# A two-layer kernel on eight cores: small weight products moved from VectorE to ScalarE and GpSimd, and three outer products exchanged for lower bounds on VectorE

## The chip, the cores and the metric

The program runs on the 8 cores of one Trainium2 chip. Each core takes 2 of the 16 batches and exchanges nothing with the others. The metric is the device time in microseconds of the slowest core. A profiled execution also gives a trace with every instruction of each engine: TensorE (PE, with its weight loads PEld), VectorE (DVE), ScalarE (ACT), GpSimd (POOL) and the DMA queues.

## The reference

Two layers, each added to its input. The first is a graph attention with four rounds over 128 nodes, the second a gated state-space block over 128 steps with 16 states and 256 channels. Cut to what matters here:

```python
for t in range(4):                               # first layer
    x_joint = concat([x_loc, xc, pl * pc])       # pl, pc, q, k, v: linear maps
    edge = sum over i in 1..4 of where(adj == i, (q @ w1[i])[:, :, None] + (k @ w2[i])[:, None, :], 0)
    prob = softmax(where(adj > 0, leaky(edge), -9e15))
    x_ctx = linear(concat([xc, prob @ v]))
x = x + linear(concat([x_loc, x_ctx]))

xr, gate = split(x @ W_in.T);  xc = silu(conv(xr + t_emb))       # second layer
xn = layernorm(xc) * ln_g + ln_b
Bm, Cm, dt = split(xn @ W_xproj.T);  dt = tanh(dt @ W_dt.T + b_dt) * 0.01
Ad = 1 + dt * A;  Bd = Bm * min(norm(xn), 1)
h = clip(h * Ad + Bd * xn, -10, 10);  y = sum over states of C * h     # 128 steps in order
out = x + ((y + D * xn) * silu(gate)) @ W_out.T
```

## The kernel before, in words

All synchronisation is written by hand: each engine has one list of instructions that it runs in order, and waits on semaphores. Nothing is reordered, so whatever stands behind a waiting instruction on its engine waits too.

**Attention.** There are eight slots (four rounds by two batches, alternating). In slot n VectorE runs, in this order: `joint` (PP), the reciprocal of the softmax sums of slot n - 1 (rsum), the two sides of the scores (R and L), the weighted values (VT), the edge maximum (ES), the next context of slot n - 1 (XC, in the last round X1), the leaky step (EL), its row maximum (nmax), and then the entries of `folds`, small products that prepare weights of the second layer or constants. ScalarE runs the exponentials (EX), the probabilities (PR) and the turned probabilities (PT) of slot n - 1, then the values (U) of slot n. TensorE runs, per slot, the product for PP (`third_part`), the score rows, the kept part of the context of slot n - 1 (`kept_context`), the last score row behind PP, the values, the turn of PR of slot n - 1, the scores of slot n, the context of n - 1, the values, its own folds and the masks of slot n + 1.

The folds: WX is the projection weight (two copies, the second from PSUM), WXG is WX times the norm's gain, WXC is WXG less its mean, PB is the offset row, to which b_dt is added, and `last_bias` a constant that the last XC step adds. In the old kernel all of these are VectorE's, in slots 2 to 6. GpSimd meanwhile prepares sides and values for later slots, then the four products WIN4, and has nothing more until the first root of the norm.

**Scans.** The second layer's recurrence is cut into 16 units (`UNITS`), 8 for each batch (`UPB`), each of 4 groups with 16 states by 8 channels. For each unit u an outer product E = XN x B is made by VectorE, GpSimd or ScalarE (`e_engine`). ScalarE makes those of several adjacent units together, state by state, with a scale from memory: 16 instructions for each of the two runs in `ACT_RUNS`. TensorE's `upper(u)` sums E along time with TRI into one of four banks and adds the upper bound. What follows differs:

- For most units, ScalarE copies that sum to HI, TensorE's `lower(u)` subtracts twice the bound in the bank, and VectorE's scan takes low from PSUM and high from HI.
- For a unit in `LOWS`, VectorE itself adds the width of the bound (WIDTH) to the bank, writes HI, and scans with low from HI and high from PSUM. There is no copy by ScalarE and no `lower` by TensorE.

The scan is four `tensor_tensor_scan` of 128 steps, into V. GpSimd's `weigh(u)` multiplies V by CR into HI, and TensorE's `collect(u)` adds the parts up to y. `upper(u)` waits until the scan of unit u - 4 has freed its bank, and for E. For a unit on ScalarE it waits until all 16 instructions of that batch are done. `lower(u - 1)` stands behind `upper(u)` in TensorE's list, then what `side[u]` holds: skip parts, collects, projections.

The names and lines that matter: the page gives the line of a helper. L294 is `outer`, L299 `weighted`, L324 any product of TensorE, L426 the turn, L698, L701 and L704 VectorE's `tt`, `ts` and `stt`, L788 ES, L797 nmax, L801 rsum, L994 the scan, L1068 every activation of ScalarE, L1275 WIN4, L1285 the product XD for the skip part.

Of the kernel before, what the change touches and what calls it, by code (L numbers as in the profile page):

```python
# [48 lines left out]
MAGIC = 1597463007.0  # L49
ROOT_STEPS = 3  # L50
NV = 6
LOWS = (11, 13)
WARM = (8, 6, 2, 1, 4, 4)
ACT_RUNS = ((5, 8), (12, 16))
NBANKS = 4
STRIP = 32
STEPROWS = 2 * T_ITER
# [27 lines left out]
def build_program(nc, xT, adj, w128, mask, rows, ind, bits, small, w16, out):  # L85
    with ExitStack() as ctx:  # L86
# [118 lines left out]
        def w(name, a=0, b=None):  # L205
            lo, hi = AT[name]
            return W[:, lo + a:(lo + b if b is not None else hi)]

        def row(name, a=0, b=None):
            lo, hi = ROW_AT[name]  # L210
            return ROWS[:, lo + a:(lo + b if b is not None else hi)]
# [44 lines left out]
        def e_engine(u):  # L256

            if any(lo <= u < hi for lo, hi in ACT_RUNS):
                return "act"
            return "dve" if u in (0, 9, 10) else "pool"  # L260

        E_ORDER = {k: [u for u in range(UNITS) if e_engine(u) == k] for k in ("act", "pool", "dve")}

# [25 lines left out]
        def outer(e, u, first=0, groups=GU):  # L289

            b, g0 = u // UPB, u % UPB * GU + first
            x4 = XN[:, b, g0 * CG:(g0 + groups) * CG].rearrange("p (g o c) -> p g o c", o=1, c=CG).broadcast_to((P, groups, NST, CG))
            b4 = BT[:, b, 0:NST].rearrange("p (o n q) -> p o n q", o=1, q=1).broadcast_to((P, groups, NST, CG))
            return e.tensor_tensor(E[:, u, first * P:(first + groups) * P].rearrange("p (g n c) -> p g n c", n=NST, c=CG),  # L294
                                   x4, b4, ALU.mult)
# [26 lines left out]
        def _(pe):  # L322
# [264 lines left out]
            def lower(u):  # L587

                pe.wait_ge(s["hi_ready"], bounded_by_pe(u))
                mm(scan_bank(u), *bounds(u, 1), False, True, skip_group_check=True).then_inc(s["lo_product"], 1)  # L590
# [89 lines left out]
                    11: lambda: collects(4, 8), 13: lambda: [project_out(0, c) for c in range(OC)], 14: lambda: collects(8, 12)}  # L680
            for u in range(UNITS):
                upper(u)
                if u >= 2 and u - 1 not in LOWS:
                    lower(u - 1)
                if u in side:
                    side[u]()
            lower(UNITS - 1)
            collects(12, UNITS - 2)
            stay_warm(4, 2)
# [6 lines left out]
        def _(v):  # L696
            def tt(o, a, b, op):
                return nc.vector.tensor_tensor(o, a, b, op)  # L698

            def ts(o, a, s1, s2, op0, op1=None):  # L700
                return nc.vector.tensor_scalar(o, a, s1, s2, op0) if op1 is None else nc.vector.tensor_scalar(o, a, s1, s2, op0, op1)  # L701
# [106 lines left out]
                else:  # L808
                    stt(X1[:, b, PAD:], bank[C_BANK[b]][:, 0:S], last_bias[:], XT[:, b, :], ALU.add, ALU.add).then_inc(s["x1_ready"], 1)

            def last_constant():
                v.wait_ge(s["last_bias_product"], 1)
                tt(last_bias[:], bank[7][:, 320:321], w("bcb"), ALU.add).then_inc(s["last_bias_ready"], 1)

            def projection_weights():
                v.wait_ge(s["w6_loaded"], 16)
                nc.vector.tensor_copy(WX[:, :, 0:2 * NST], w("wxp").rearrange("p (c n) -> p c n", c=OC)).then_inc(s["wx_ready"], 1)
                v.wait_ge(s["dt_fold_product"], 1)
                nc.vector.tensor_copy(WX[:, :, 2 * NST:], bank[6][:, 256:256 + OC * NST].rearrange("p (c n) -> p c n", c=OC)).then_inc(s["wx_ready"], 1)

            def gained_weights():
                v.wait_ge(s["wx_ready"], 2)
                for c in range(OC):
                    ts(WXG[:, c, :], WX[:, c, :], w("lngc", c, c + 1), None, ALU.mult).then_inc(s["wxg_ready"], 1)

            def centred_weights():

# [2 lines left out]
                for c in range(OC):  # L830
                    stt(WXC[:, c, :], bank[6][:, 256:256 + 3 * NST], -1.0 / DI, WXG[:, c, :], ALU.mult, ALU.add).then_inc(s["wxc_ready"], 1)

            def offset():
                v.wait_ge(s["offset_product"], 1)
                v.wait_ge(s["last_bias_product"], 1)
                nc.vector.tensor_copy(PB[:], bank[7][:, 256:256 + 3 * NST]).then_inc(s["affine_ready"], 1)

            def step_bias():
                v.wait_ge(s["rows_loaded"], 16)
                v.wait_ge(s["affine_ready"], 1)  # L840
                tt(PB[:, 2 * NST:], PB[:, 2 * NST:], row("bdt"), ALU.add).then_inc(s["affine_ready"], 1)

            folds = {2: projection_weights, 4: centred_weights, 5: lambda: (offset(), last_constant())}
            v.wait_ge(s["mask_kept"], 1)
            for n in range(SLOTS):
                if n == 0:
                    v.wait_ge(s["adj_loaded"], 16)
                    masks(0)
                else:
                    joint(n)  # L850
                if n > 0:
                    inverse_sums(n - 1)
                both_sides(n)
                weighted_values(n)
                if n == 0:
                    masks(1)
                edges(n)
                if n > 0:
                    next_context(n - 1)
                leaky(n)  # L860
                row_maximum(n)
                if n in folds:
                    folds[n]()
                if n == 3:
                    gained_weights()
                if n == 6:
                    step_bias()

            def spread(b):
                v.wait_ge(s["xs_ready"], b + 1)  # L870
# [86 lines left out]
                v.wait_ge(s["xn_ready"], 1)  # L957
                outer(nc.vector, 0, i * GU // 2, GU // 2).then_inc(s["e_dve_ready"], 1)

            def outer_dve(u):  # L960
                v.wait_ge(s["bt_ready"], u // UPB + 1)
                v.wait_ge(s["xn_ready"], u // UPB + 1)
                outer(nc.vector, u).then_inc(s["e_dve_ready"], 1)

            def causal(b):
                v.wait_ge(s["mt_product"], b + 1)
                v.wait_ge(s["tri_ready"], b + 1)
# [75 lines left out]
            scan(4)  # L1043
            scan(5)
            scan(6)
            outer_dve(9)
            scan(7)
            causal(1)
            outer_dve(10)
            scan(8)  # L1050
            gate(0, 0)
            for u in range(UPB + 1, UNITS):
# [13 lines left out]
        def _(act):  # L1066
            def a_(o, i, f, bias=0.0, scale=1.0, **k):
                return nc.scalar.activation(o, i, f, bias=bias, scale=scale, **k)  # L1068
# [30 lines left out]
            def exponentials(n):  # L1099
                act.wait_ge(s["max_ready"], n + 1)  # L1100
                a_(EX[:, n, :], EL[:, n, :], ACT.Exp, bias=nmax[:, n:n + 1], accum_out=sums[:, n:n + 1]).then_inc(s["exp_ready"], 1)
# [14 lines left out]
            for n in range(SLOTS):  # L1116
                if n > 0:
                    exponentials(n - 1)
                    probabilities(n - 1)
                    keep_turned(n - 1)  # L1120
                keep_values(n)
                if n == 0:
                    act.wait_ge(s["xrows_product"], 1)
                    a_(XROWS[:].rearrange("p b t -> p (b t)"), bank[6][0:RROWS, 2 * P:4 * P], ACT.Copy).then_inc(s["xrows_kept"], 1)
                if n == B + 1:
                    act.wait_ge(s["final_fold_product"], 1)
                    a_(F1[:], bank[7][:, 256:384], ACT.Copy).then_inc(s["final_fold_ready"], 1)
                    a_(F2[:], bank[7][:, 384:512], ACT.Copy).then_inc(s["final_fold_ready"], 1)
                if n == 2:
                    act.wait_ge(s["rows_loaded"], 16)  # L1130
                    a_(nA[:, 0, :], row("alog"), ACT.Tanh).then_inc(s["alog_tanh"], 1)
            exponentials(SLOTS - 1)
            probabilities(SLOTS - 1)

# [45 lines left out]
            def upper(u):  # L1180
                act.wait_ge(s["hi_product"], u + 1)
                a_(HI[:, u, :], scan_bank(u), ACT.Copy).then_inc(s["hi_ready"], 1)
# [37 lines left out]
            second_part(1)  # L1220
            running_sums(1)
            upper(5)
            outer_states(1, 0, 2)
            upper(6)
            outer_states(1, 2, 2)
            upper(7)
            keep_rows(1)
            outer_states(1, 4, 2)
            upper(8)
            keep_weights(1)  # L1230
            outer_states(1, 6, 3)
            upper(9)
            outer_states(1, 9, 3)
            upper(10)
            outer_states(1, 12, 4)
            for u in range(11, UNITS):
                if u not in LOWS:
                    upper(u)
# [2 lines left out]
        def _(pool):  # L1241
# [31 lines left out]
            pool.wait_ge(s["w7_loaded"], 16)  # L1273
            for k in range(TAPS):
                tt(WIN4[:, k, :], w("winx"), row("conv", k * DI, (k + 1) * DI), ALU.mult).then_inc(s["win4_ready"], 1)  # L1275
            def reorder(b, c):

                pool.wait_ge(s["xn_ready"], b + 1)
                nc.gpsimd.tensor_copy(XQ[:, b, c * P:(c + 1) * P].rearrange("p (g j q) -> p j g q", j=GU, q=CG),  # L1279
                                      XN[:, b, c * P:(c + 1) * P].rearrange("p (j g q) -> p j g q", j=GU, q=CG)).then_inc(s["xq_ready"], 1)  # L1280
# [21 lines left out]
            def outer_pool(u):  # L1302

                pool.wait_ge(s["bt_ready"], u // UPB + 1)
                pool.wait_ge(s["xn_ready"], u // UPB + 1)
                outer(nc.gpsimd, u).then_inc(s["e_pool_ready"], 1)
# [19 lines left out]
            weigh(2)  # L1326
            outer_pool(8)
            weigh(3)
            outer_pool(11)
            weigh(4)  # L1330
            reorder(1, 0)
            weigh(5)
# [103 lines left out]
```

## Time and profile before

| | |
|---|---|
| time, median of 3 runs | 93.26 us (93.0 to 93.36) |
| time of the profiled execution | 93.44 us |
| its span, slowest core (3); all cores | 91.7 us; 90.1 to 91.7 us |
| granted TensorE clock, all cores | 0.993 to 1.000 |
| PE busy | 83.2 us (91%) |
| PEld busy | 63.5 us (69%) |
| DVE busy | 67.1 us (73%) |
| POOL busy | 47.1 us (51%) |
| ACT busy | 40.1 us (44%) |

The span runs from the first to the last instruction, and the time holds 1.74 us more. TensorE's ends are modelled, and products overlap, so a busy TensorE is not yet the bound. The shares are averages over stages: the slots of the attention end at about 46 us, the second layer's preparation at about 52, and the scans fill the rest.

### The profile page before, as it was taken

To read this page: it belongs to the slowest core of one execution; us is meant where nothing else is said; L and a number is where in the kernel's file an instruction comes from. 1 tells how busy PE (TensorE), PEld (TensorE's weight loads), DVE (VectorE), ACT (ScalarE), POOL (GpSimd) and SP (SyncE) were. 2 spreads that over 40 slices of the span, in tenths; PEclk is the share of its full clock that TensorE was granted. 3 is DMA by queue.
4 is the path that set the end of the run, shared out by engine and by line. 5 is a ranking of instruction groups with operands and counts; after the bars stand their busy time and mean duration, and the time that the engine had idled before them with its cause. 6 is when DMAs were issued, how large, how long until landed. Compare 5 with 4: busy or idle time off the path is not lost.

```text
span 91.7 us, 2000 instructions; the slowest of 8 cores (90.1 to 91.7 us)
## 1 busy us (share of the span) xinstructions
PE 83.2 (91%) x692; PEld 63.5 (69%) x692; DVE 67.1 (73%) x223; ACT 40.1 (44%) x126; POOL 47.1 (51%) x76
## 2 busy tenths in 40 slices
PE   5999999999997899999989879899999999997870
PEld 2437797767876688777767559677977797984330
DVE  4020549787869688776558699989899979998940
ACT  6001406625325242333354397978594755222000
POOL 3000104999999000000003289999999986687600
PEclk9999999999999999999999999999999999999999
DMA  2998199920000000000000000000000000000001
GB/s 44 194 206 234 58 206 312 213 77 4 0 0 0 0 7 0 4 0 0 0 0 7 0 0 4 4 0 0 7 0 0 0 0 7 0 0 20 9 0 29
DMA packets 2091, 3.77 MB, mean 41 GB/s; under 512 B 257, under 2 KB 1298, under 8 KB 2082
## 3 DMA queue, kind: packets, MB, share of 16 engines
q1 hardware_dynamic: 1648, 3.29, 14.0%
q10 hardware_dynamic: 434, 0.36, 1.8%
q8 instruction: 5, 0.08, 0.3%
q14 instruction: 4, 0.03, 0.1%
HBM read 3.52 MB, written 0.13 MB: 40 GB/s over the span
## 4 chain that ended last, share of the span: by engine, by line
PE 51%; POOL 24%; issue 12%; DVE 8%; POOLq 2%; ACT 0%
PE banks L324 50%; POOL HI L299 7%; POOL E L294 6%; POOL HI L1264 2%; POOL XQ L1279 2%; POOL left_bias L1254 2%; POOL XD L1285 2%; DVE L L704 2%; DVE ES L788 2%; POOLq L86 1%; POOL HI L1267 1%; POOL HI L1266 1%; DVE V L994 1%; POOL right_bias L1256 1%; DVE WXG L701 1%
## 5 line engine op out<-in xcount | busy, mean ns | idle before, releaser
L299 POOL TENSOR_TENSOR HI<-V,CR 128x512 f32<-128x512 f32 x15 | 19.6, 1309 | 3.8 <-DVE V L994 3.8
L994 DVE TENSOR_TENSOR_SCAN V<-banks,HI 128x128 f32<-128x128 f32 x56 | 18.8, 398 | 1.6 <-PE banks L324 1.5
L324 PE MATMUL banks<-TRI,E 128*128 128x128 f32 x128 | 17.7, 281 | 0.2 <-DVE E L294 0.2
L324 PEld LDWEIGHTS banks<-TRI,E 128*128 128x128 f32 x128 | 15.9, 191 | 1.9 <-issue 1.1
L1068 ACT ACTIVATE HI<-banks 128x512 f32<-128x512 f32 x14 | 8.3, 595 | 11.4 <-PE banks L324 11.2
L1290 POOL TENSOR_TENSOR root<-root_of,consts 128x1 f32<-128x1 f32 x2 | 1.3, 650 | 18.5 <-DVE root_of L701 18.5
L324 PE MATMUL banks<-Y,BITS 128*128 128x512 bf16 (+1 forms) x31 | 9.5, 375 | 1.1 <-ACT HI L1068 1.1
L324 PE MATMUL banks<-idle 128*128 128x512 bf16 x25 | 9.2, 514 | 1.0 <-DVE idle L706 1.0
L1068 ACT ACTIVATE E<-XN,BT 128x96 f32<-128x96 f32 (+1 forms) x32 | 10.0, 379 | 0.0
L324 PE MATMUL banks<-XC,W 128*128 128x128 f32 x44 | 9.3, 293 | 0.0
L788 DVE TENSOR_REDUCE ES<-banks 128x128 f32<-128x512 f32 x8 | 5.5, 690 | 2.7 <-PE banks L324 2.7
L294 POOL TENSOR_TENSOR E<-XN,BT 128x512 f32<-128x512 f32 x6 | 6.3, 1065 | 2.0 <-DVE E L294 2.0
L324 PEld LDWEIGHTS banks<-XC,W 128*128 128x128 f32 x44 | 6.7, 190 | 0.6 <-DVE WXC L704 0.2
L324 PEld LDWEIGHTS banks<-idle 128*128 128x128 bf16 x25 | 3.0, 131 | 4.7 <-issue 3.3
L1068 ACT ACTIVATE U<-banks 128x128 f32<-128x128 f32 x8 | 2.2, 278 | 8.1 <-PE banks L324 8.1
L324 PE MATMUL banks<-HI,W 128*32 128x128 f32 x128 | 4.9, 278 | 0.5 <-POOL HI L299 0.5
L1250 POOL CAST IDENT<-BITS 128x128 f32<-128x128 bf16 x1 | 0.3, 290 | 9.0 <-DMA BITS<-bits 9.0
L1068 ACT ACTIVATE EX<-EL,nmax 128x128 f32<-128x128 f32 x8 | 3.2, 401 | 3.5 <-DVE nmax L797 3.5
L324 PEld LDWEIGHTS banks<-HI,W 128*32 128x32 f32 x128 | 3.1, 109 | 2.4 <-POOL HI L299 1.5
L324 PE MATMUL banks<-R,L 8*128 8x128 f32 x64 | 4.0, 321 | 0.7 <-DVE L L701 0.2
L1068 ACT ACTIVATE PR<-EX,rsum 128x128 f32<-128x128 f32 x8 | 3.2, 402 | 3.1 <-DVE rsum L801 3.1
L324 PEld LDWEIGHTS banks<-Y,BITS 128*128 128x128 bf16 x31 | 3.1, 99 | 2.1 <-ACT HI L1068 1.8
(178 smaller groups left out, 177.9 us busy)
## 6 DMA issues: line engine op xcount, KB each, us to landing
ROWS<-rows SPq DMA_DIRECT2D x1, 912.0 KB, 7.1
W<-w SPq DMA_DIRECT2D x2, 256.0 KB, 4.2
W<-w SPq DMA_DIRECT2D x1, 512.0 KB, 7.9
W<-w SPq DMA_DIRECT2D x2, 192.0 KB, 6.4
W<-w SPq DMA_DIRECT2D x1, 320.0 KB, 7.0
W<-w SPq DMA_DIRECT2D x1, 288.0 KB, 3.4
XT<-xT ACTq DMA_DIRECT2D x1, 128.0 KB, 3.8
ADJ<-adj ACTq DMA_DIRECT2D x1, 128.0 KB, 5.1
```

Of the source, the lines that this page charges most:

```text
L294: return e.tensor_tensor(E[:, u, first * P:(first + groups) * P].rearrange("p (g n c) -> p g n c", n=NST, c=CG), x4, b4, ALU.mult)
L299: return e.tensor_tensor(HI[:, u, :].rearrange("p (g t) -> p g t", g=GU), V[:, u % NV, :].rearrange("p (g t) -> p g t", g=GU), CR[:, u // ...
L324: return nc.tensor.matmul(o, a, b, start=start, stop=stop, **k)
L704: return nc.vector.scalar_tensor_tensor(out=o, in0=a, scalar=sc, in1=b, op0=op0, op1=op1)
L788: nc.vector.tensor_reduce(ES[:, n, :], banks[:, 0:TYPES, cols(n % B)].rearrange("p k j -> p j k"), AX.X, ALU.max).then_inc(s["es_ready"], 1)
L994: x = nc.vector.tensor_tensor_scan(V[:, u % NV, cols(g)], low[:, cols(g)], high[:, cols(g)], 0.0, ALU.max, ALU.min)
L1068: return nc.scalar.activation(o, i, f, bias=bias, scale=scale, **k)
L1254: ts(left_bias[:, B * t:B * (t + 1)], row_bias[:, B * t:B * (t + 1)], pick[:, 2 * t:2 * t + 1], pick[:, 2 * t + 1:2 * t + 2], ALU.mult, AL ...
L1264: ts(VXB[:, n, :], XVALS[:, b, :], pv[:, n:n + 1], pvb[:, n:n + 1], ALU.mult, ALU.add).then_inc(s["xvals_ready"], 1)
L1279: nc.gpsimd.tensor_copy(XQ[:, b, c * P:(c + 1) * P].rearrange("p (g j q) -> p j g q", j=GU, q=CG), XN[:, b, c * P:(c + 1) * P].rearrange(" ...
L1285: tt(XD[:, b, :], XQ[:, b, :], row("dskip"), ALU.mult).then_inc(s["xd_ready"], 1)
L1290: tt(root[:, 0, b:b + 1], root_of[:, 0, b:b + 1], consts[:, 3:4], ALU.pow).then_inc(s["norm_root"], 1)
```

## The change

Two edits that touch different stages.

The fold edit takes six of VectorE's ops in slots 2 to 6 to other engines. ScalarE gets the first WX copy in slot 2, both WXG products in slot 4 (they were in slot 3), and the PB copy and `last_bias` in slot 5, each behind the U of its slot. GpSimd gets the add of b_dt to PB, behind WIN4. VectorE keeps the second WX copy and WXC.

The scan edit changes who makes the outer products of units 9 to 11: 9 goes from VectorE to GpSimd, 10 from VectorE to ScalarE, 11 from GpSimd to ScalarE. ScalarE's second run then covers units 10 to 15 and each of its 16 instructions is 192 wide, not 128. Units 9, 10 and 12 join 11 and 13 in `LOWS`. As unit 9 has no `lower`, `lower(8)` moves ahead of `upper(9)`.

```diff
-LOWS = (11, 13)
+LOWS = (9, 10, 11, 12, 13)
-ACT_RUNS = ((5, 8), (12, 16))
+ACT_RUNS = ((5, 8), (10, 16))
...
-            return "dve" if u in (0, 9, 10) else "pool"
+            return "dve" if u == 0 else "pool"
...
                 upper(u)
-                if u >= 2 and u - 1 not in LOWS:
+                if u >= 2 and u - 1 not in LOWS and u != UPB + 1:
                     lower(u - 1)
                 if u in side:
                     side[u]()
+                if u == UPB:
+                    lower(u)
...
-            def projection_weights():
-                v.wait_ge(s["w6_loaded"], 16)
-                nc.vector.tensor_copy(WX[:, :, 0:2 * NST], w("wxp").rearrange("p (c n) -> p c n", c=OC)).then_inc(s["wx_ready"], 1)
+            def step_weights():
                 v.wait_ge(s["dt_fold_product"], 1)
                 nc.vector.tensor_copy(WX[:, :, 2 * NST:], bank[6][:, 256:256 + OC * NST].rearrange("p (c n) -> p c n", c=OC)).then_inc(s["wx_ready"], 1)
-            folds = {2: projection_weights, 4: centred_weights, 5: lambda: (offset(), last_constant())}
+            folds = {2: step_weights, 4: centred_weights}
...
-                if n == 3:
-                    gained_weights()
-                if n == 6:
-                    step_bias()
...
             scan(6)
-            outer_dve(9)
             scan(7)
             causal(1)
-            outer_dve(10)
             scan(8)
...
+                    act.wait_ge(s["w6_loaded"], 16)
+                    a_(WX[:, :, 0:2 * NST], w("wxp").rearrange("p (c n) -> p c n", c=OC), ACT.Copy).then_inc(s["wx_ready"], 1)
+                if n == 4:
+                    act.wait_ge(s["wx_ready"], 2)
+                    for c in range(OC):
+                        a_(WXG[:, c, :], WX[:, c, :], ACT.Copy, scale=w("lngc", c, c + 1)).then_inc(s["wxg_ready"], 1)
+                if n == 5:
+                    act.wait_ge(s["offset_product"], 1)
+                    act.wait_ge(s["last_bias_product"], 1)
+                    a_(PB[:], bank[7][:, 256:256 + 3 * NST], ACT.Copy).then_inc(s["affine_ready"], 1)
+                    a_(last_bias[:], bank[7][:, 320:321], ACT.Identity, bias=w("bcb")).then_inc(s["last_bias_ready"], 1)
...
             upper(5)
-            outer_states(1, 0, 2)
+            outer_states(1, 0, 3)
             upper(6)
-            outer_states(1, 2, 2)
+            outer_states(1, 3, 3)
             upper(7)
             keep_rows(1)
-            outer_states(1, 4, 2)
+            outer_states(1, 6, 4)
             upper(8)
             keep_weights(1)
-            outer_states(1, 6, 3)
-            upper(9)
-            outer_states(1, 9, 3)
-            upper(10)
-            outer_states(1, 12, 4)
+            outer_states(1, 10, 6)
...
+            pool.wait_ge(s["affine_ready"], 1)
+            tt(PB[:, 2 * NST:], PB[:, 2 * NST:], row("bdt"), ALU.add).then_inc(s["affine_ready"], 1)
...
-            outer_pool(11)
+            outer_pool(9)
```

## Rows read from the trace of the kernel before

**Rows 1.** The page's first line

```profile
span 91.7 us, 2000 instructions; the slowest of 8 cores (90.1 to 91.7 us)
```

**Rows 2.** Chain of waits in order of time: start us, us, what

```profile
28.84 0.68 DVE WXG L701 x2
```

**Rows 3.** Timeline, slots 3 and 4: start us, us, engine, line, op, tiles, count [idle before <-releaser]

```profile
27.22 2.48 POOL L1275 TENSOR_TENSOR WIN<-W,ROWS 128x256 f32<-128x256 f32 x4
...
27.94 0.67 DVE L704 SCALAR_TENSOR_TENSOR EL<-ES 128x128 f32<-128x128 f32 x1
...
28.84 0.90 DVE L701 TENSOR_SCALAR WXG<-WX,W 128x48 f32<-128x48 f32 x2
...
28.96 0.40 ACT L1068 ACTIVATE EX<-EL,nmax 128x128 f32<-128x128 f32 x1 [0.38 <-DVE nmax L797]
...
29.66 0.34 DVE L704 SCALAR_TENSOR_TENSOR PP<-banks,W,PL 128x128 f32<-128x128 f32 x1
...
31.21 0.50 PE L324 MATMUL banks<-R,L 8*128 8x128 f32 x8
```

**Rows 4.** Timeline, end of slot 2 and start of slot 3, TensorE and VectorE

```profile
24.45 0.44 PE L324 MATMUL banks<-XC,W 128*128 128x128 f32 x2
...
24.93 0.35 DVE L704 SCALAR_TENSOR_TENSOR PP<-banks,W,PL 128x128 f32<-128x128 f32 x1
```

**Rows 5.** Timeline, EX to PR in slot 5, PR to scores in slot 6

```profile
33.29 0.40 ACT L1068 ACTIVATE EX<-EL,nmax 128x128 f32<-128x128 f32 x1 [0.61 <-DVE nmax L797]
...
34.07 0.40 ACT L1068 ACTIVATE PR<-EX,rsum 128x128 f32<-128x128 f32 x1 [0.29 <-DVE rsum L801]
...
38.13 0.40 ACT L1068 ACTIVATE PR<-EX,rsum 128x128 f32<-128x128 f32 x1 [0.60 <-DVE rsum L801]
...
38.67 0.30 PE L426 MATMUL banks<-IDENT,PR 128*128 128x128 f32 x1
...
38.90 0.50 PE L324 MATMUL banks<-R,L 8*128 8x128 f32 x8
```

**Rows 6.** Timeline, slot 4, ScalarE's values and VectorE's WXC

```profile
32.40 0.28 ACT L1068 ACTIVATE U<-banks 128x128 f32<-128x128 f32 x1 [1.01 <-PE banks L324]
...
33.17 0.31 DVE L704 SCALAR_TENSOR_TENSOR WXC<-banks,WXG 128x48 f32<-128x48 f32 x2
```

**Rows 7.** Timeline of VectorE, units 6 to 15

```profile
68.90 1.72 DVE L294 TENSOR_TENSOR E<-XN,BT 128x512 f32<-128x512 f32 x1
...
70.54 1.35 DVE L994 TENSOR_TENSOR_SCAN V<-banks,HI 128x128 f32<-128x128 f32 x4
...
72.00 1.23 DVE L294 TENSOR_TENSOR E<-XN,BT 128x512 f32<-128x512 f32 x1
...
75.26 2.69 DVE L994 TENSOR_TENSOR_SCAN V<-banks,HI 128x128 f32<-128x128 f32 x8 [0.57 <-PE banks L324]
...
77.87 0.66 DVE L698 TENSOR_TENSOR HI<-banks,WIDTH 128x512 f32<-128x512 f32 x1
...
78.57 1.35 DVE L994 TENSOR_TENSOR_SCAN V<-HI,banks 128x128 f32<-128x128 f32 x4
...
84.32 2.62 DVE L994 TENSOR_TENSOR_SCAN V<-banks,HI 128x128 f32<-128x128 f32 x8 [0.39 <-PE banks L324]
```

**Rows 8.** Timeline of TensorE: lower bound of unit 7, skip part, unit 10

```profile
69.51 0.65 PE L324 MATMUL banks<-Y,BITS 128*128 128x512 bf16 x3
...
72.74 0.52 PEld L324 LDWEIGHTS banks<-IDENT,XD 128*128 128x128 f32 x4 [0.56 <-POOL XD L1285]
...
73.63 0.97 PEld L324 LDWEIGHTS banks<-TRI,E 128*128 128x128 f32 x8
```

**Rows 9.** Timeline of ScalarE, outer products, 96 and 128 wide

```profile
53.18 1.16 ACT L1068 ACTIVATE E<-XN,BT 128x96 f32<-128x96 f32 x4
...
70.94 0.98 ACT L1068 ACTIVATE E<-XN,BT 128x128 f32<-128x128 f32 x3
...
75.54 1.26 ACT L1068 ACTIVATE E<-XN,BT 128x128 f32<-128x128 f32 x4
```

More of the change, by code:

```diff
@@ L809, in next_context @@
                     stt(X1[:, b, PAD:], bank[C_BANK[b]][:, 0:S], last_bias[:], XT[:, b, :], ALU.add, ALU.add).then_inc(s["x1_ready"], 1)
-            def last_constant():
-                v.wait_ge(s["last_bias_product"], 1)
-                tt(last_bias[:], bank[7][:, 320:321], w("bcb"), ALU.add).then_inc(s["last_bias_ready"], 1)
-            def projection_weights():
-                v.wait_ge(s["w6_loaded"], 16)
-                nc.vector.tensor_copy(WX[:, :, 0:2 * NST], w("wxp").rearrange("p (c n) -> p c n", c=OC)).then_inc(s["wx_ready"], 1)
+            def step_weights():
                 v.wait_ge(s["dt_fold_product"], 1)
                 nc.vector.tensor_copy(WX[:, :, 2 * NST:], bank[6][:, 256:256 + OC * NST].rearrange("p (c n) -> p c n", c=OC)).then_inc(s["wx_ready"], 1)
[L821 to L824, printed above, removed]
             def centred_weights():
@@ L831, in centred_weights @@
                     stt(WXC[:, c, :], bank[6][:, 256:256 + 3 * NST], -1.0 / DI, WXG[:, c, :], ALU.mult, ALU.add).then_inc(s["wxc_ready"], 1)
[L833 to L841, printed above, removed]
-            folds = {2: projection_weights, 4: centred_weights, 5: lambda: (offset(), last_constant())}
+            folds = {2: step_weights, 4: centred_weights}
             v.wait_ge(s["mask_kept"], 1)
@@ L958, in outer_half @@
                 outer(nc.vector, 0, i * GU // 2, GU // 2).then_inc(s["e_dve_ready"], 1)
[L960 to L963, printed above, removed]
             def causal(b):
```

## The prediction

> **What bounds the kernel now.** I read the chain of waits in order of time first. Half of it is TensorE's, but it holds 0.68 us of VectorE's two WXG products [rows 2], and runs through the scans in one long TensorE piece. Then I read the timeline of each stretch by engine, because TensorE works through a fixed order and a long busy piece only says that something in its queue came late. The other seven cores show the same waits of VectorE, at other absolute times.
>
> In the attention slots a slot goes ES, XC, EL, nmax on VectorE, then the next slot's PP, then TensorE's rows, R and L, scores. A fold on VectorE stands between nmax and the next PP. It costs only where PP then starts later than TensorE's product for it. In slot 3 that product runs 24.45 to 24.89 and PP starts 24.93 [rows 4], so TensorE ends last and the two WX copies ahead of PP are covered. Slots 6 and 7 repeat this: PP starts 0.04 us behind the end of its product each time. The exception is slot 4. GpSimd's four WIN4 products run from 27.22 to 29.70; in that time EL takes 0.67 us and the two WXG products 0.90, where WXC's two take 0.31 later [rows 3, 6]. PP stands behind them, at 29.66.
>
> In the scans VectorE is nearly always busy from 68.90 on; it waits 0.57 and 0.39 us for TensorE [rows 7]. Two of the ops between the scans are the outer products of units 9 and 10.
>
> **The fold part.** It takes WX's first copy, two WXG, the PB copy, last_bias (to ScalarE) and the PB add (to GpSimd) off VectorE.
> - Slots 3, 6, 7: nothing, since TensorE's product covers them [rows 4]. If that cover were gone, each copy would be worth some 0.1 to 0.2 us.
> - Slot 4: PP can take WXG's place, 28.84 in place of 29.66, 0.82 us earlier. What is late next is the softmax of slot 3, which TensorE turns ahead of the scores. EX starts at 28.96 and does not move. In the next slot EX to PR is 33.29 to 34.07, 0.78; PR to the turn is 0.54 and the turn to the scores 0.23 in slot 6 [rows 5]. So the scores start at 28.96 + 0.78 + 0.54 + 0.23 = 30.51, not 31.21 [rows 3]: 0.70 us gained, with 0.82 as the upper end. EL's own stretch stays, as neither EL nor WIN4 moves.
> - Slot 5: WXC now waits for ScalarE's WXG. ScalarE's queue there is U at 32.40 (0.28), then the two products; VectorE wants them at 33.17, 0.77 later [rows 6]. The nearest ScalarE rows with a scale from memory are outer-product columns, pitch 0.30 and 0.39 for one [rows 9]. With some 0.2 for U's pitch they end 33.29 at the latest (narrower ones earlier), so WXC is 0 to 0.12 late. VectorE's PP and TensorE's kept context are behind it. I take 0.05, since 48 columns are fewer than 128.
> - Slot 6: ScalarE's PB copy and last_bias wait for TensorE's last_bias product, and EX of slot 5 is queued behind them. That product and EX's input are due within about 0.3 us of each other: 0 to 0.1. But here PR starts 0.60 us after its releaser (rsum), where slot 5 has 0.29, so the turn at 38.67 sets the scores [rows 5]. This happens at the same instruction on all cores. With five more instructions ahead it may move to a place with slack: 0 to 0.11 gained. I take the two as cancelling.
> - The PB add on GpSimd: GpSimd has nothing else between WIN4 and the first root, far behind slot 7, and the projections that need it wait for that root too: nothing.
>
> Sum of the fold part: 0.70 - 0.05 = **0.65 us** (0.45 to 0.95). Behind it everything waits on the chain and no load is still due, so all of it arrives at the scans.
>
> One rule bears on this. The trace shows EL at 0.67 us beside WIN4, and WXC's kind short beside nothing [rows 3, 6]. The Trainium skill, "SBUF — State Buffer", section "SBUF: two separate sides", says that GpSimd and VectorE share a port pair as a lock held for the whole instruction, for which a VectorE op with two SBUF inputs competes. By that rule the PB add, newly on GpSimd, could block a VectorE op. It would fall beside PP, whose first input is in PSUM, so the sum stays. Were it EL, I estimate the stretch at what EL shows over PP, 0.67 - 0.34 = 0.33, and the sum of this part would be 0.32.
>
> **The scan part,** in the old kernel's clock.
> - Unit 9's product (68.90, 1.72, next scan at 70.54) goes to GpSimd in unit 11's place, at the same cost. It filled a wait: scan 7 needs lower(7), the second of three products from 69.51, done about 70.12 [rows 8]. So 70.54 - 70.14 = 0.40 is gained, not 1.64.
> - Unit 10's takes 1.23, and the next op begins some 0.08 before its end (two scans of 2.69 from 75.26, the next op at 77.87): 1.15 gained [rows 7].
> - Scan 8: lower(8) moves ahead of upper(9) and is done at about 71.5. With scan 7 at 70.14, the causal product at 71.42, scan 8 starts at about 71.60.
> - Units 9, 10 and 12 become lower bounds on VectorE, an add of 0.66 and 0.70 to its scan [rows 7]: 3 x 0.70 = 2.10 added, all on VectorE's path. That add ran with GpSimd busy, so I expect no stretch.
> - TensorE drops three `lower` products (about 0.22 each), and ScalarE three copies that only they needed. So hi products come earlier, and VectorE's waits of 0.57 and 0.39 can close. Placing scans at 1.305 (two in 2.61, 75.26 to 77.87) and each add at 0.70, with gates and MT as now: scan 9's add 73.1, scan 10's 75.1, scan 11's 77.1, scan 12's 79.4, scan 13's 81.4, scan 14 at 83.78. TensorE has each hi product 0.3 us or more before, and lower(14) at 83.5, its weakest margin. Scan 14 started 84.32 [rows 7]: **0.54 us** gained. VectorE is then the bound.
> - Check as a balance: 0.40 + 1.15 + 0.57 + 0.39 = 2.51 freed, 2.10 added: 0.41. Bounds: 0 if TensorE's margins fail, 0.7 if the adds hide better.
> - ScalarE's outer products of units 10 to 15 are now needed by upper(10). TensorE reached that at 73.63 after a 0.56 us wait for XD [rows 8], now at about 73.4, as lower(8) moved and GpSimd is no longer held by unit 9's product. Width 192 is not in the trace: 96 columns take 1.16 for four, 128 take 1.26 [rows 9], so 0.025 per 32 columns, pitch 0.34 and 0.45 for one. The last six start at 70.94 and end 70.94 + 5 x 0.34 + 0.45 = 73.1: 0.3 us ahead. A pitch as for 128 ends 72.9. Twice that pitch is the upper bound, below.
>
> **Sum.** The profiled execution is 93.44 us (span 91.7 [rows 1], 1.74 around it). 93.44 - 0.65 - 0.54 = 92.25. The median is 0.18 below it: 92.07, I say **92.0**.
>
> **Rivals.**
> - *Scans give theirs back* (0.15): the margins on TensorE or ScalarE fail by some tenths, only the folds count: 93.26 - 0.65 = 92.6. For: 0.2 to 0.3 us are small margins. Against: they fail only one by one.
> - *The adds are simply added* (0.1): VectorE's waits for TensorE stay, so 2.10 - 1.15 - 0.40 = 0.55 lost, and 93.26 - 0.65 + 0.55 = 93.16, no change. Against: three products and a wait leave TensorE's queue.
> - *Only the scans count* (0.05): WXG on ScalarE holds WXC as long as it held PP; 92.7.
> - *Slower* (0.07): ScalarE's products come too late for upper(10). Place: the last six start at 70.94, with about 0.4 in hand, and seven of the same width run ahead of them in one queue with the copies of units 7 and 8. With pitch p they end at 70.54 + 7 x (p - 0.34) + 6 x p + 0.1. TensorE wants them at 73.4, and VectorE has about 0.36 in hand. The whole gain of 1.19 is gone at 73.4 + 0.36 + 1.19 = 74.95, so from p = 0.515 on. Were the pitch double that of 128 (0.60), they end at 76.06, 2.3 us are lost, 93.26 - 1.19 + 2.3 = 94.4. Against: 0.025 per 32 columns [rows 9].
> - *More* (0.13): turn and PR also come free (0.82 + 0.11) and the scans give 0.7: 91.6.
>
> **How the numbers follow.** The forecast has 0.50. About 0.5% (0.47 us) is what a measurement can tell from no change. Faster by more: 0.50 + 0.15 + 0.05 + 0.13 = 0.83; same 0.10; slower 0.07. The range 91.4 to 92.8 takes in the forecast with its bounds (91.6 to 92.8) and all cases but the adds and the slower one.
>
> **What would show it.** Right: in slot 4 PP follows nmax without a gap and the scores come 0.7 us earlier; slots 3, 5, 6 and 7 keep their length; scans 7 to 14 follow each other on VectorE with no wait for TensorE over 0.1 us. Wrong: upper(10) waiting for ScalarE's E, a VectorE wait ahead of WXC, or hi products that come after VectorE is free.

## The result and the profile after

| | before | changed |
|---|---|---|
| time, median of 4 runs | 93.19 us (93.0 to 93.36) | 91.72 us (91.6 to 91.87) |
| ratio, 95% interval | | 0.9841 (0.9825 to 0.9858) |
| profiled execution, its span | 93.44 us, 91.7 us | 91.64 us, 89.9 us |
| DVE, PE, POOL, ACT busy | 67.1, 83.2, 47.1, 40.1 us | 65.1, 82.3, 46.4, 39.9 us |

The change takes 1.47 us off the median; 92.0 was forecast. The slowest core of the profiled execution is another one than before, and it begins its slots 0.23 us earlier (the edge maximum of slot 3 at 26.84 and not 27.07). So I compare lengths from a common point of both traces, not clock times. Lines of the file have moved: the scan is L966, VectorE's adds L700, its `ts` and `stt` L703 and L706, the edge maximum L790, any activation L1038.

The timeline of VectorE in slots 3 to 5 of the changed kernel (start us, us, engine, line, op, tiles, count, idle before and its releaser) answers to [rows 3, 6]:

```profile
26.84 0.69 DVE L790 TENSOR_REDUCE ES<-banks 128x128 f32<-128x512 f32 x1 [0.37 <-PE banks L324]
...
27.71 0.66 DVE L706 SCALAR_TENSOR_TENSOR EL<-ES 128x128 f32<-128x128 f32 x1
28.40 0.29 DVE L799 TENSOR_REDUCE nmax<-EL 128x1 f32<-128x128 f32 x1
28.61 0.34 DVE L706 SCALAR_TENSOR_TENSOR PP<-banks,W,PL 128x128 f32<-128x128 f32 x1
29.25 0.16 DVE L803 RECIPROCAL rsum<-sums 128x1 f32<-128x1 f32 x1 [0.30 <-ACT EX L1038]
...
30.86 0.69 DVE L790 TENSOR_REDUCE ES<-banks 128x128 f32<-128x512 f32 x1 [0.48 <-PE banks L324]
...
32.04 0.29 DVE L799 TENSOR_REDUCE nmax<-EL 128x1 f32<-128x128 f32 x1
32.37 0.32 DVE L706 SCALAR_TENSOR_TENSOR WXC<-banks,WXG 128x48 f32<-128x48 f32 x2
...
34.74 0.69 DVE L790 TENSOR_REDUCE ES<-banks 128x128 f32<-128x512 f32 x1 [0.37 <-PE banks L324]
```

PP follows nmax at once, and EL is as long as before. VectorE now waits for the softmax (0.30 us ahead of rsum), which was named as the next thing to be late. From edge maximum to edge maximum slot 4 takes 4.02 us where it took 4.72 (31.79 - 27.07). WXC starts 0.33 us behind the start of nmax; in the old kernel it was 0.20.

ScalarE's timeline in slots 4 to 6 shows why, and what became of the late PR of [rows 5]:

```profile
31.53 0.28 ACT L1038 ACTIVATE U<-banks 128x128 f32<-128x128 f32 x1 [0.86 <-PE banks L324]
31.71 0.55 ACT L1038 ACTIVATE WXG<-WX,W 128x48 f32<-128x48 f32 x2
...
35.97 0.21 ACT L1038 ACTIVATE PB<-banks 128x48 f32<-128x48 f32 x1 [0.34 <-PE banks L324]
36.08 0.26 ACT L1038 ACTIVATE last_bias<-banks,W 128x1 f32<-128x1 f32 x1
36.24 0.40 ACT L1038 ACTIVATE EX<-EL,nmax 128x128 f32<-128x128 f32 x1
...
37.03 0.40 ACT L1038 ACTIVATE PR<-EX,rsum 128x128 f32<-128x128 f32 x1 [0.29 <-DVE rsum L803]
```

WXG ends at 32.26. WXC, due at 32.24 (0.20 us behind the start of nmax, as in the old kernel), starts at 32.37, so it waited for WXG. PR of slot 5 now comes 0.29 us after its releaser, as in the slots around it.

VectorE through the scans, which answers to [rows 7]:

```profile
65.42 2.69 DVE L966 TENSOR_TENSOR_SCAN V<-banks,HI 128x128 f32<-128x128 f32 x8 [0.34 <-PE banks L324]
69.27 1.37 DVE L966 TENSOR_TENSOR_SCAN V<-banks,HI 128x128 f32<-128x128 f32 x4 [1.16 <-PE banks L324]
...
70.74 1.36 DVE L966 TENSOR_TENSOR_SCAN V<-banks,HI 128x128 f32<-128x128 f32 x4
72.01 0.27 DVE L706 SCALAR_TENSOR_TENSOR Z<-banks,GATE 128x128 f32<-128x128 f32 x1
72.19 0.68 DVE L700 TENSOR_TENSOR HI<-banks,WIDTH 128x512 f32<-128x512 f32 x1
72.91 1.35 DVE L966 TENSOR_TENSOR_SCAN V<-HI,banks 128x128 f32<-128x128 f32 x4
74.18 0.67 DVE L700 TENSOR_TENSOR HI<-banks,WIDTH 128x512 f32<-128x512 f32 x1
...
82.44 0.28 DVE L706 SCALAR_TENSOR_TENSOR Z<-banks,GATE 128x128 f32<-128x128 f32 x1
82.64 2.62 DVE L966 TENSOR_TENSOR_SCAN V<-banks,HI 128x128 f32<-128x128 f32 x8
85.29 0.69 DVE L299 TENSOR_TENSOR HI<-V,CR 128x512 f32<-128x512 f32 x1
```

The wait ahead of scan 7, which unit 9's product used to fill, is there again (1.16 us). From then on VectorE waits for nobody until its last weighing: five units with an add of 0.7 us, scan on scan. From the scans of units 5 and 6 to those of units 14 and 15 it takes 82.64 - 65.42 = 17.22 us, where it took 84.32 - 66.29 = 18.03: 0.81 us less.

### The profile page after: what moved, and what is told of

Read it like the earlier page. It is cut to its first block, busy times and chain, and to the rows that moved or that the text cites. A ratio compares the mean times of both kernels' runs of the same rounds, so it can differ in the third digit from the quotient of the medians.

```text
span 89.9 us, 1992 instructions; the slowest of 8 cores (89.0 to 89.9 us)
## 1 busy us (share of the span) xinstructions
PE 82.3 (92%) x689; PEld 63.0 (70%) x689; DVE 65.1 (72%) x218; ACT 39.9 (44%) x128; POOL 46.4 (52%) x77
## 4 chain that ended last, share of the span: by engine, by line
PE 36%; POOL 26%; DVE 18%; issue 14%; POOLq 2%; ACT 1%; DVEq 0%; ACTq 0%
PE banks L324 35%; POOL HI L299 9%; DVE V L966 6%; POOL E L294 6%; DVE HI L700 3%; DVE ES L790 2%; POOL HI L1241 2%; POOL left_bias L1231 2%; DVE L L706 2%; POOLq L86 1%; POOL HI L1244 1%; POOL HI L1243 1%; POOL XQ L1258 1%; POOL right_bias L1233 1%; DVE EL L706 1%
## 5 line engine op out<-in xcount | busy, mean ns | idle before, releaser
L299 POOL TENSOR_TENSOR HI<-V,CR 128x512 f32<-128x512 f32 x15 | 19.1, 1279 | 3.9 <-DVE V L966 3.9
L966 DVE TENSOR_TENSOR_SCAN V<-banks,HI 128x128 f32<-128x128 f32 x44 | 14.8, 399 | 1.7 <-PE banks L324 1.7
L1038 ACT ACTIVATE HI<-banks 128x512 f32<-128x512 f32 x11 | 6.5, 593 | 11.6 <-PE banks L324 11.4
L1038 ACT ACTIVATE E<-XN,BT 128x96 f32<-128x96 f32 (+1 forms) x32 | 10.7, 405 | 0.0
L324 PE MATMUL banks<-Y,BITS 128*128 128x512 bf16 (+1 forms) x28 | 9.0, 375 | 1.1 <-ACT HI L1038 1.1
L790 DVE TENSOR_REDUCE ES<-banks 128x128 f32<-128x512 f32 x8 | 5.5, 690 | 2.7 <-PE banks L324 2.7
L966 DVE TENSOR_TENSOR_SCAN V<-HI,banks 128x128 f32<-128x128 f32 x20 | 6.8, 402 | 0.2
L1038 ACT ACTIVATE U<-banks 128x128 f32<-128x128 f32 x8 | 2.2, 278 | 8.2 <-PE banks L324 8.2
L1038 ACT ACTIVATE PR<-EX,rsum 128x128 f32<-128x128 f32 x8 | 3.2, 402 | 2.4 <-DVE rsum L803 2.4
```

Of the source, the lines that this page charges most:

```text
L299: return e.tensor_tensor(HI[:, u, :].rearrange("p (g t) -> p g t", g=GU), V[:, u % NV, :].rearrange("p (g t) -> p g t", g=GU), CR[:, u // ...
L324: return nc.tensor.matmul(o, a, b, start=start, stop=stop, **k)
L790: nc.vector.tensor_reduce(ES[:, n, :], banks[:, 0:TYPES, cols(n % B)].rearrange("p k j -> p j k"), AX.X, ALU.max).then_inc(s["es_ready"], 1)
L966: x = nc.vector.tensor_tensor_scan(V[:, u % NV, cols(g)], low[:, cols(g)], high[:, cols(g)], 0.0, ALU.max, ALU.min)
```

## The experiments

All ran beside the kernel before. Two lengths of each trace are used below: **slots** is from the edge maximum of slot 3 to that of slot 7, **scans** from the scan of unit 5 to VectorE's last weighing (85.29 in the changed kernel).

| kernel | slots, us | scans, us | median, us | ratio (95%) |
|---|---|---|---|---|
| before | 16.14 | 20.69 | 93.19 to 93.30 | 1 |
| changed | 15.48 | 19.87 | 91.72 | 0.9841 (0.9825 to 0.9858) |
| fold_alone | 15.48 | 20.70 | 92.46 | 0.9926 (0.9902 to 0.9951) |
| scan_alone | as before | 19.87 | 92.45 | 0.9917 (0.9889 to 0.9945) |
| wxg_on_vector | 16.13 | 19.86 | 92.46 | 0.9922 (0.9896 to 0.9948) |
| outers_only | as changed | 20.35 | 92.31 | 0.9910 (0.9883 to 0.9938) |
| adds_only | 15.34 | 21.41 | 93.30 | 1.0004 (0.9992 to 1.0016) |
| four_twice | as changed | 21.00 | 92.92 | 0.9956 (0.9932 to 0.9981) |
| no_low_12 | as changed | 19.85 | 91.82 | 0.9842 (0.9824 to 0.9861) |
| wxg_early | 15.19 | as changed | 91.59 | 0.9819 (0.9795 to 0.9843) |
| win4_late | 15.10 | as changed | 91.42 | 0.9811 (0.9787 to 0.9836) |
| both_better | 15.03 | as changed | 91.35 | 0.9798 (0.9776 to 0.9819) |
| late_collect | as changed | 19.37 | 91.10 | 0.9773 (0.9756 to 0.9791) |
| all_better | as both_better | 19.38 | 90.67 | 0.9725 (0.9707 to 0.9743) |

"As" stands where the edit leaves that stretch's instructions as they were and its length is within 0.03 us. The slots of adds_only are shorter with the same instructions; the part on the two leaks says why. The lengths are those of the slowest core of one profiled execution.

My theory: the fold part is WXG alone, which stood on VectorE beside WIN4; the scan part is an exchange on VectorE, in which products that lie on its path and waits for TensorE go and adds come. The rivals: every fold counts by its length; the scan part comes from TensorE's three missing products, or from VectorE's work alone.

**The two edits, each alone.** For the first, the scan lines of the diff are undone; for the second, the fold lines.

```diff
# fold_alone, against the changed kernel
-LOWS = (9, 10, 11, 12, 13)
+LOWS = (11, 13)
...
# scan_alone, against the kernel before
-LOWS = (11, 13)
+LOWS = (9, 10, 11, 12, 13)
...
```

> The fold edit alone, the scans as before. From the two traces: the edge maxima of slots 3 to 7 moved by 0.00, -0.70, -0.56, -0.66, -0.66 us against slot 3, so 0.66 us less than before: 92.5 us. If the two edits lean on each other (a scan stretch that begins earlier meets other work of GpSimd), less than 0.4 or more than 0.9.

> The scan edit alone, the folds as before. From the two traces scan 14 gained 0.81 us over the scan of unit 5, so 92.4 us. The two alone then add up to the whole, 1.47 us, within 0.15. If they share a gain, the sum of the two is above 1.47 by more than that.

92.46 and 92.45 us. By the ratios 0.74% and 0.83%, together 1.57%, against 1.59% for the whole: within the intervals the edits share nothing and add up. The traces say the same, 0.66 us in the slots of the one and 0.82 in the scans of the other. The rivals in which only the folds or only the scans count are out.

**WXG back on VectorE.**

```diff
-                if n == 4:                       # ScalarE
-                    act.wait_ge(s["wx_ready"], 2)
-                    for c in range(OC):
-                        a_(WXG[:, c, :], WX[:, c, :], ACT.Copy, scale=w("lngc", c, c + 1)).then_inc(s["wxg_ready"], 1)
...
+                if n == 3:                       # VectorE
+                    v.wait_ge(s["wx_ready"], 2)
+                    for c in range(OC):
+                        ts(WXG[:, c, :], WX[:, c, :], w("lngc", c, c + 1), None, ALU.mult).then_inc(s["wxg_ready"], 1)
```

> The changed kernel with only the two WXG products put back on VectorE in slot 3; the first WX copy, PB, last_bias and the PB add stay moved. If WXG is the whole of the fold part, all of its 0.66 us is lost but some 0.1 us (PR of slot 5, which came late in the old kernel): 92.25 to 92.4. If each fold that leaves VectorE counts, as their lengths say (0.20 + 0.20 + 0.15 + 0.17 us), then half or more of it stays: 92.0 or less.

92.46 us, just above the 92.25 to 92.4 expected, and its slots take 16.13 us, within 0.01 of the old kernel's. Four of the six folds have left VectorE here and nothing is gained in the slots. In its timeline of VectorE the gap between nmax and PP is back:

```profile
28.29 0.29 DVE L799 TENSOR_REDUCE nmax<-EL 128x1 f32<-128x128 f32 x1
28.49 0.90 DVE L703 TENSOR_SCALAR WXG<-WX,W 128x48 f32<-128x48 f32 x2
29.31 0.34 DVE L706 SCALAR_TENSOR_TENSOR PP<-banks,W,PL 128x128 f32<-128x128 f32 x1
```

I had left 0.1 us for the late PR of slot 5. That did not come, for a reason that ScalarE's timeline of this kernel shows:

```profile
36.42 0.21 ACT L1042 ACTIVATE PB<-banks 128x48 f32<-128x48 f32 x1 [0.35 <-PE banks L324]
36.77 0.26 ACT L1042 ACTIVATE last_bias<-banks,W 128x1 f32<-128x1 f32 x1
36.92 0.39 ACT L1042 ACTIVATE EX<-EL,nmax 128x128 f32<-128x128 f32 x1
...
37.70 0.40 ACT L1042 ACTIVATE PR<-EX,rsum 128x128 f32<-128x128 f32 x1 [0.29 <-DVE rsum L803]
```

last_bias starts 0.35 us behind PB, in the changed kernel 0.11. So a gap of about a quarter of a microsecond sits three instructions ahead of PR, and three instructions (WX, PB, last_bias) were put ahead of it. (The three from the gap to PR are last_bias, EX and the reading of EX's sums, whose row is left out above.) EX stands behind the gap and is late.

So moving WXG makes the whole of the fold part, some 0.10 us of it by way of ScalarE's gap in slot 6. How much of WXG's 0.90 us comes from WIN4 beside it was not tried: no run has WXG on VectorE with WIN4 out of the way.

**Outer products alone, adds alone.**

```diff
# outers_only
-LOWS = (9, 10, 11, 12, 13)
+LOWS = (11, 13)
...
-                if u >= 2 and u - 1 not in LOWS and u != UPB + 1:
+                if u >= 2 and u - 1 not in LOWS:
...
-                if u == UPB:
-                    lower(u)
...
             outer_states(1, 10, 6)
+            upper(9)
+            upper(10)
# adds_only
-ACT_RUNS = ((5, 8), (10, 16))
+ACT_RUNS = ((5, 8), (12, 16))
...
-            return "dve" if u == 0 else "pool"
+            return "dve" if u in (0, 9, 10) else "pool"
...
```

> The changed kernel with the outer products where the change puts them, but with only units 11 and 13 as lower bounds on VectorE, TensorE's order and ScalarE's copies of units 9 and 10 as before (behind its last six products). VectorE then has 2.1 us less to do than in the changed kernel. If VectorE's work alone sets the scans, 91.0 or less. If the scans of units 8 to 10 wait for TensorE's lower products, as the old trace has it (0.57 and 0.39 us of waits), only some 0.25 us of the scan part's 0.81 stay: 92.3.

> The changed kernel with units 9, 10 and 12 as lower bounds on VectorE and TensorE's new order, but the outer products where they were: 9 and 10 on VectorE, 11 on GpSimd. Against the changed kernel VectorE gets back unit 9's product (0.40 us beyond a wait it fills) and unit 10's (1.15), so if VectorE is the bound all of 1.55 is lost: 93.2 to 93.3, no better than before. If TensorE's three fewer lower products were what counted, most of the gain stays: under 92.3.

Neither half does what the two do together. Moving the products alone leaves 20.69 - 20.35 = 0.34 us of the 0.82, at 92.31 us; VectorE has 2.1 us less to do than in the changed kernel and is slower. Its timeline shows that it waits for TensorE:

```profile
72.04 1.37 DVE L964 TENSOR_TENSOR_SCAN V<-banks,HI 128x128 f32<-128x128 f32 x4 [1.02 <-PE banks L324]
73.32 0.27 DVE L704 SCALAR_TENSOR_TENSOR Z<-banks,GATE 128x128 f32<-128x128 f32 x1
74.25 2.69 DVE L964 TENSOR_TENSOR_SCAN V<-banks,HI 128x128 f32<-128x128 f32 x8 [0.67 <-PE banks L324]
```

outers_only also puts lower(8) back behind upper(9), and scan 8 starts at 72.04 right behind lower(8), the second of two products from 71.41 to 72.00. That order is not what holds the scans up: scan 9 starts at 74.25 right behind lower(9), the second of two from 73.62 to 74.21, which stands behind upper(10) in either order. The times can't tell this kernel from fold_alone, as the intervals overlap; the 0.34 us is read from the trace, where the scans take 20.35 or 20.36 us on all eight cores.

The adds alone cost 21.41 - 20.69 = 0.72 us: three adds of 0.70 against the waits that close. VectorE waits for nobody there between 66 and 86 us. That eats the whole fold part, and the time is that of the kernel before (1.0004). So VectorE's work alone does not set the scans, nor do TensorE's three products: a chain that passes between the two does, and the change turns waiting time into adds.

**ScalarE's margin.** Four more products ahead of its last six.

```diff
+            for n in range(10, 14):
+                o = WIN4[:, n - 10, 0:192].rearrange("p (g c) -> p g c", c=CG)
+                x = XN[:, 1, 2 * GU * CG:8 * GU * CG].rearrange("p (g c) -> p g c", c=CG)
+                a_(o, x, ACT.Copy, scale=BT[:, 1, n:n + 1])
             outer_states(1, 10, 6)
```

> The changed kernel with four more products of 192 columns on ScalarE ahead of its last six, written to a free tile, which nothing reads. In the changed trace the last six end at 72.25 us and unit 10's products begin at 72.44, so four more (0.35 us each, 1.4 us) make TensorE 1.2 us late there. VectorE has 0.4 us in hand, so 0.85 to 0.95 us are lost: 92.6. If ScalarE has slack of its own (over 1 us), nothing: 91.7.

92.92 us, 1.2 above the changed kernel, and 21.00 - 19.87 = 1.13 in the trace: more than the 0.95. The timeline of ScalarE in the changed kernel, then, in the second fence, ScalarE, TensorE and VectorE in this one:

```profile
70.07 2.18 ACT L1038 ACTIVATE E<-XN,BT 128x192 f32<-128x192 f32 x6
```

```profile
70.16 1.48 ACT L1038 ACTIVATE WIN<-XN,BT 128x192 f32<-128x192 f32 x4
71.54 2.17 ACT L1038 ACTIVATE E<-XN,BT 128x192 f32<-128x192 f32 x6
...
73.86 1.13 PE L324 MATMUL banks<-TRI,E 128*128 128x128 f32 x8 [1.17 <-ACT E L1038]
...
75.24 0.69 DVE L700 TENSOR_TENSOR HI<-banks,WIDTH 128x512 f32<-128x512 f32 x1 [0.89 <-PE banks L324]
```

Counted from the scan of unit 5, the last six come 71.54 - 70.07 - 0.09 = 1.38 us later (0.09 is 65.51 - 65.42). Unit 10's products on TensorE, at 72.44 in the changed kernel, come 73.86 - 72.44 - 0.09 = 1.33 later. So ScalarE is ahead of TensorE by 0.05 us at most. (Counted by the weight loads of the same products, 72.36 and 73.83, it is nothing: 1.38 later.) VectorE's add for unit 10 comes 75.24 - 74.18 - 0.09 = 0.97 later, so VectorE has the 0.36 in hand that the forecast gave it. Of the rest, 0.16, some 0.12 is scan 14 waiting for lower(14): it starts 0.32 us behind the gate's start, not 0.20, and 0.04 behind the end of lower(14). The slower rival's mechanism is there, and the change stands at most 0.05 us from its start and 0.4 from its cost.

**One add fewer.**

```diff
-LOWS = (9, 10, 11, 12, 13)
+LOWS = (9, 10, 11, 13)
```

> The changed kernel with unit 12 not a lower bound on VectorE, so with its copy on ScalarE and its lower product on TensorE. VectorE has 0.70 us less to do. If VectorE alone sets the end, 91.0. If lower(14), done 0.08 us ahead of scan 14 in the changed trace and itself behind GpSimd's weighing of unit 11, is as late, nothing is gained: 91.6 to 91.8.

91.82 us and a ratio of 0.9842: nothing. Of the three new lower bounds on VectorE, unit 12's is worth nothing. Counted from the scan of unit 5, scan 12 starts 0.50 us earlier than in the changed kernel and scan 14 only 0.03, as it now waits for lower(14):

```profile
82.73 2.63 DVE L966 TENSOR_TENSOR_SCAN V<-banks,HI 128x128 f32<-128x128 f32 x8 [0.37 <-PE banks L324]
```

**The two leaks of the fold part.**

```diff
# wxg_early: the same block of ScalarE, ahead of keep_values(n)
# win4_late
+            pool.wait_ge(s["leaky_ready"], 5)
             for k in range(TAPS):
                 tt(WIN4[:, k, :], w("winx"), row("conv", k * DI, (k + 1) * DI), ALU.mult).then_inc(s["win4_ready"], 1)
```

> The changed kernel with ScalarE's two WXG products ahead of the values of slot 4, where ScalarE sits idle for 0.86 us, not behind them. In the changed trace WXC starts 0.33 us after the row maximum, in the old one 0.20, and the edge maximum of slot 5 comes 0.14 us later against slot 4. If that is WXC's wait for WXG, 0.13 us come back: 91.6. If it is something else, nothing.

> The changed kernel with GpSimd's four WIN4 products held until VectorE's leaky step of slot 4 is done, so that they lie between two leaky steps. If EL's 0.66 us in slot 3 (0.28 in the others) is contention with WIN4, EL takes 0.28 there, and 0.25 to 0.38 us come off: 91.4. If EL is long for another reason, nothing, and if the products then meet other work of VectorE, a loss.

> Both of the other two edits on the changed kernel. If the causes are separate, their gains add: 0.4 to 0.5 us, 91.25. If the chain through ScalarE's softmax takes over, no more than the larger of the two.

With WXG early, slot 5 takes 34.67 - 30.92 = 3.75 us, not 3.88 (34.74 - 30.86): the 0.13 is back. All eight cores show it. The time, 91.59, cannot tell that from nothing, as the intervals overlap. With WIN4 late the median is 91.42, and its interval still overlaps a little too (0.9836 against 0.9825). The trace is clear: EL takes 0.28 us in slot 3, its usual length (first fence, VectorE with WIN4 late), and the slots take 15.09 or 15.10 us on all eight cores. The second fence is VectorE and GpSimd of the kernel with WXG early, where WIN4 is where it was:

```profile
27.66 0.28 DVE L706 SCALAR_TENSOR_TENSOR EL<-ES 128x128 f32<-128x128 f32 x1
```

```profile
27.05 2.47 POOL L1252 TENSOR_TENSOR WIN<-W,ROWS 128x256 f32<-128x256 f32 x4
...
27.92 0.52 DVE L706 SCALAR_TENSOR_TENSOR EL<-ES 128x128 f32<-128x128 f32 x1
```

Here EL started 0.87 us behind WIN4 and took 0.52; in the changed kernel, with WIN4 from 26.98, it started 0.73 behind and took 0.66. Both end 1.39 us behind WIN4's start, and with WIN4 in its old place every kernel's slowest core shows 1.38 to 1.40. On one core of fold_alone EL starts 1.15 behind and takes only 0.28. So EL is not slowed in a fixed proportion beside GpSimd: it ends at a fixed point of GpSimd's work, near the end of the second of four products (half of 2.47 is 1.24). That it waits there for that product is how I read it; the trace has no row for the wait itself. The slots of this kernel gained 0.29 us in the trace, of which 0.13 are WXG's.

The other 0.16 are not of its edit. On two of the eight cores of the changed kernel, 1 and 3, EL takes 0.52 us too, and the slots 15.33 and 15.34; on the other six it takes 0.65 to 0.68, and the slots 15.47 to 15.49. Here are core 1's VectorE and GpSimd:

```profile
27.30 0.52 DVE L706 SCALAR_TENSOR_TENSOR EL<-ES 128x128 f32<-128x128 f32 x1
```

```profile
26.43 2.47 POOL L1252 TENSOR_TENSOR WIN<-W,ROWS 128x256 f32<-128x256 f32 x4
```

The two kinds part in slot 2. There either GpSimd's product beside EL is long (0.59 and not 0.44) or EL is (0.41 and not 0.28), and so WIN4 lies later or earlier against EL of slot 3. Which of them it is differs from core to core of one execution, and the slowest core of adds_only is of the second kind. So 0.15 us between two slowest cores is no gain until the other cores have been read.

Both together give 15.03 us in the slots and 91.35 us, 0.37 below the changed kernel, with intervals apart. In the slots 0.13 and 0.38 nearly add to the 0.45.

**A better order at the end.** lower(14) stood behind the collects of units 8 to 11, and these behind GpSimd.

```diff
-LOWS = (9, 10, 11, 12, 13)
+LOWS = (9, 10, 11, 13)
...
-                    ... 14: lambda: collects(8, 12)}
+                    ... 15: lambda: collects(8, 12)}
...
                 if u == UNITS - 3:
                     result(0)
+                if u == UNITS - 2:
                     gate(B - 1, 0)
```

> The changed kernel with unit 12 not a lower bound on VectorE, and TensorE's collects of units 8 to 11 behind upper(15) and lower(14) and not ahead of them; VectorE's third gate moves behind scan 14. Unit 12 alone gave nothing, as scan 14 then waited 0.37 us for lower(14). If that order is what held it, scan 14 now follows the result of batch 0 at once, some 0.5 us earlier, and 0.3 to 0.5 us come off: 91.3. If the tail (weighing of unit 14, collects) is late anyway, nothing.

> The same with the two edits in the attention slots (WXG ahead of U, WIN4 between two leaky steps), which gave 0.4 us together. The stretches are apart, so the gains add: 0.8 us below the changed kernel, 90.9. If one takes cover from the other, 91.2 or more.

91.10 us, 0.62 off, more than expected. Scan 14 follows the result at once:

```profile
81.80 0.27 DVE L700 TENSOR_TENSOR OUT<-banks,X 128x128 f32<-128x128 f32 x1
81.98 1.35 DVE L966 TENSOR_TENSOR_SCAN V<-banks,HI 128x128 f32<-128x128 f32 x4
...
84.82 0.69 DVE L299 TENSOR_TENSOR HI<-V,CR 128x512 f32<-128x512 f32 x1
86.07 0.29 DVE L706 SCALAR_TENSOR_TENSOR Z<-banks,GATE 128x128 f32<-128x128 f32 x1 [0.55 <-PE banks L324]
```

The scans give 0.50 of it, as expected. The tail gives the rest: from the last weighing to the last gate 1.25 us, where it was 1.44 (85.29 to 86.73). GpSimd's last weighing is earlier against VectorE's by the same 0.19, since the gate now stands behind scan 14. The edit moves three things, the add of unit 12, the collects and the gate. The first alone gave nothing; the other two were not tried apart. With the two edits in the slots it is 90.67 us, 0.9725 of the kernel before and 1.05 us below the changed one, the best of all.

## Why the prediction was right, and where it was off

The forecast was 92.0 us in a range of 91.4 to 92.8, and 91.72 came. By its steps:

- *Slots 3 and 7 give nothing, WXG in slot 4 gives 0.70 us, then the softmax is late:* as forecast. Slot 4 gained 4.72 - 4.02 = 0.70, rsum waits for EX, and with WXG back the gain is gone.
- *WXC 0.05 us late:* the term was too small. Slot 5 lost 3.88 - 3.74 = 0.14. I had bounded it at 0.12 and taken less, since 48 columns are fewer than 128. ScalarE's two products of 48 took 0.55 us, only 0.13 less than two of 128 in the outer products (0.68). So one of the signs for wrong, a VectorE wait ahead of WXC, did show, at 0.13 us (32.24 to 32.37); the others did not. Slot 6 gave 0.10 where I had let two effects cancel: the late PR went away. The two misses cancel by luck: 0.65 forecast, 0.66 measured in the slots.
- *The lock's rule (the Trainium skill, "SBUF — State Buffer", "SBUF: two separate sides"):* the PB add on GpSimd stretched nothing, as the sum had it: it runs from 36.26 to 36.48, and PP beside it takes 0.35 us as in other slots. EL's end at a fixed 1.39 us behind WIN4's start, whatever its own start, agrees with a lock for the whole instruction. Slot 2 does not: on the slowest core GpSimd's product starts at 23.65 and EL at 23.80, and it is GpSimd's that is long (0.59) and EL that keeps its 0.28. GpSimd's times are rough, so that stays open.
- *Unit 9's product is worth 0.40 and not 1.64:* as forecast; 1.16 us of the wait that it filled came back. *lower(8) early, scan 8:* 1.47 us behind scan 7, forecast 1.46.
- *Scan part 0.54 us:* here the sum was mis-sized; it measured 0.81 at scan 14. The mechanism held as far as VectorE waits for nobody from scan 7 on. From scan 8 to scan 14 I had 83.78 - 71.60 = 12.18 us, and the trace has 82.64 - 70.74 = 11.90. Of these 0.28, the six scans make 0.21: I had placed each at 1.305 us, and the next op starts 1.27 behind it (72.91 to 74.18). The old trace had the 1.27 too, from the scan at 78.57 to its gate at 79.84. The other 0.07 are the gates, two of which took 0.18 (72.01 to 72.19), against small losses at adds and at the result.
- *The check as a balance, 0.41:* its waits were too small. It took 0.57 and 0.39, the idle time that the profile names. Counted from the start of the gate to the start of the scan behind it, less the 0.18 that a gate needs, the old kernel loses 0.64 ahead of scan 9 (74.44 to 75.26), 0.20 ahead of scan 12 (79.84 to 80.22) and 0.48 ahead of scan 14 (83.66 to 84.32). That is 1.32 in place of 0.96, and the balance comes to 0.77, near the 0.81.
- *ScalarE 0.3 us ahead of upper(10):* too much; four_twice puts it at 0.05 at most. The width of 192 itself was right (six in 2.18 us, forecast 2.15). But TensorE's weight loads for upper(10) came at 72.36 + 0.87 = 73.23 in the old clock and not at 73.4 (0.87 is 66.29 - 65.42), and some 0.12 us pass from the end of ScalarE's products (73.71 in four_twice) to the load (73.83), which the sum had left out. What VectorE has in hand, 0.36, was right.
- *lower(14) as the weakest margin:* right, and closer than thought. It ended 0.08 us ahead of scan 14, and no_low_12 and late_collect show that it and VectorE bind together. So "VectorE is then the bound" holds only up to scan 14: with 0.70 us less work on VectorE nothing was gained.

The rival in which the adds are simply added is what adds_only is. It didn't happen because unit 9's and 10's products left at the same time.

## What to carry to other kernels

A small op on an engine costs what its successor loses, and that is read in each place: the folds of slots 3, 6 and 7 gave nothing by leaving VectorE, and WXG alone cost 0.7 us, since it stood ahead of PP and of the softmax's sums. Beside GpSimd's work it took 0.90 us. Where two engines pass a chain back and forth, relieving one of them gave little (0.34 us) or cost (0.72) here; the gain came from giving work to the one that waits, at the place where it waits. Once a chain is balanced, the order of the other engine's queue is the next thing to try: moving one block of collects and a gate, with one add fewer, gave 0.6 us where each of the two edits gave 0.7.

## What was not expected of the hardware

- ScalarE has a gap of some 0.3 us at a fixed place in its list of instructions: ahead of PR of slot 5 in the old kernel, 0.60 us after rsum and not 0.29 [rows 5], on all eight cores. With three instructions put ahead it was three earlier, between PB and last_bias. With five it would stand ahead of U of slot 5, where ScalarE waits for TensorE anyway, and it does not show. What makes the gap was not tried and stays open.
- An activation with a scale from memory on 48 columns took 0.55 us for two, and on 128 columns 0.68: 80 columns more cost only 0.13 us for two, so most of either is fixed.
